# Conditioning columns as dot products on VectorE, bias rows by broadcast DMA, and another fill of TensorE's waits

**Trace summary.** One profiled execution on the slowest core, in us unless ns is written; L12 is line 12 of the kernel. 1 busy time (PEld: TensorE's weight loads), 2 busy tenths in 40 slices (PEclk: granted clock), 3 DMA queues, 4 the chain that ended last, 5 costly groups with the idle time before them and its releaser, 6 DMA issues.

```text
span 262.9 us, 7026 instructions; the slowest of 8 cores (257.9 to 262.9 us)
## 1 busy us (share of the span) xinstructions
PE 230.3 (88%) x2825; PEld 160.1 (61%) x2825; DVE 142.1 (54%) x360; ACT 132.2 (50%) x199; POOL 75.0 (29%) x180
## 2 busy tenths in 40 slices
PE   7598769999999999989998899997886588988886
PEld 6347434455756578678787786776674134466655
DVE  4675979976772161531724543824563996054240
ACT  2345236477469634375478656364440059822541
POOL 6149321325123020130305816222164222020020
PEclk9999999999799995999999999999999869999999
DMA  5677405122110140240000000000043000000000
GB/s 99 186 174 194 135 3 141 54 56 55 48 47 3 49 109 7 56 116 2 0 2 0 1 0 2 0 2 2 4 117 96 0 2 3 3 0 2 2 0 20
DMA packets 10548, 11.81 MB, mean 45 GB/s; under 512 B 2196, under 2 KB 7557, under 8 KB 10518
## 3 DMA queue, kind: packets, MB, share of 16 engines
q10 hardware_dynamic: 3024, 5.93, 8.3%
q1 hardware_dynamic: 6310, 3.76, 5.6%
q0 software_dynamic: 1184, 1.68, 2.3%
HBM read 6.90 MB, written 0.13 MB: 27 GB/s over the span
## 4 chain that ended last, share of the span: by engine, by line
PE 58%; DVE 16%; ACT 9%; issue 8%; DMA 5%; POOL 2%; POOLq 0%; ACTq 0%; DVEq 0%
PE bank L1326 8%; DVE mx L993 6%; PE bank L1387 4%; PE bank L1299 3%; PE bank L1364 3%; PE bank L1338 3%; PE bank L1304 3%; PE bank L1265 3%; PE bank L1268 2%; DMA qs<-mrow 2%; PE bank L1517 2%; PE bank L1480 2%; PE bank L1417 2%; PE bank L1213 2%; DVE xf L1006 2%
## 5 line engine op out<-in xcount | busy, mean ns | idle before, releaser
L746 ACT ACTIVATE pr<-bank 128x1024 f32<-128x1024 f32 x48 | 47.1, 1025 | 32.6 <-PE bank L1304 21.8
L993 DVE TENSOR_REDUCE mx<-bank 128x2 f32<-128x1024 f32 x48 | 56.0, 1216 | 13.6 <-PE bank L1268 9.1
L591 POOL TENSOR_TENSOR rstd<-var,eps_pow 128x2 f32<-128x2 f32 (+1 forms) x17 | 11.1, 655 | 76.5 <-DVE var L953 76.5
L1517 PE MATMUL bank<-ones 128*128 128x128 f32 x182 | 27.2, 286 | 1.0 <-DVE mx L993 1.0
L1517 PEld LDWEIGHTS bank<-ones 128*128 128x128 f32 x182 | 24.0, 198 | 4.1 <-DVE mx L993 2.5
L1326 PE MATMUL bank<-pr,va 128*32 128x256 f32 x384 | 24.9, 384 | 0.3 <-ACT pr L746 0.2
L1006 DVE TENSOR_REDUCE xf<-bank 128x8 f32<-128x616 f32 x16 | 12.0, 793 | 24.2 <-PE bank L1343 18.3
L1030 DVE TENSOR_TENSOR x<-x,bank 128x128 f32<-128x128 f32 (+1 forms) x15 | 5.2, 349 | 26.6 <-PE bank L1508 13.9
L1326 PEld LDWEIGHTS bank<-pr,va 128*32 128x32 f32 x384 | 10.5, 109 | 9.5 <-issue 2.7
L1364 PE MATMUL bank<-qx,kblk 32*77 32x128 f32 x320 | 12.3, 289 | 2.9 <-DVE xmtb L1013 1.6
L1299 PE MATMUL bank<-mask_k,identb 64*64 64x512 bf16 x64 | 12.8, 393 | 2.1 <-DMA qs<-mrow 1.9
(11 more groups left out here) (263 smaller groups left out, 483.0 us busy)
## 6 DMA issues: line engine op xcount, KB each, us to landing
held_last_w<-last_w ACTq DMA_DIRECT2D x4, 358.0 KB, 3.2
ks<-qp POOLq DMA_DIRECT2D x16, 64.0 KB, 2.4
ks<-qp SPq DMA_DIRECT2D x12, 64.0 KB, 3.0
qs<-qp SPq DMA_DIRECT2D x12, 64.0 KB, 2.7
held_late_w<-late_w ACTq DMA_DIRECT2D x2, 320.0 KB, 3.2
va<-setup_m ACTq DMA_DIRECT2D x2, 320.0 KB, 3.0
ks<-setup_o ACTq DMA_DIRECT2D x2, 298.5 KB, 3.3
qs<-qp POOLq DMA_DIRECT2D x9, 64.0 KB, 2.6
```

The costliest lines, as they stand in the source:

```text
L591: pool.tensor_tensor(rstd[s][:, i:i + n_], var[s][:, i:i + n_], eps_pow[:, 0:1].to_broadcast([P, n_]), ALU.pow).then_inc(pool_done, 1)
L746: act.activation(pr[:, at:at + 2, :], wide(k), ACT.Exp, scale=SCALE).then_inc(act_done, 1)
L993: dve.tensor_reduce(dst[:, :, g, qb], b[:, :, :], AX.X, ALU.max).then_inc(dve_done, 1)
L1517: pe.matmul(dummy[:, 0:P], ones[:, :], ones[:, :], start=True, stop=True)
```

**Timings so far.**

| what | value |
|---|---|
| time before (median of 2) | 265.85 us |
| the profiled execution: its time / its span | 264.73 us / 262.9 us |
| TensorE busy | 230.3 us (88%), 2825 matmul records |
| VectorE busy / ScalarE busy / GpSimd busy | 142.1 / 132.2 / 75.0 us |
| chain that ended last: TensorE / VectorE / ScalarE | 58% / 16% / 9% |
| mean granted TensorE clock, cores 0 to 7 | 0.947 to 0.974 |
| DMA packets, MB | 10548, 11.81 |

**Task.**

```python
mod = c @ adaLN_W + adaLN_b                        # layer 0: 9 columns of 128: shifts, scales, gates
x = x + g_msa * self_attention(ln(x) * (1 + sc_msa) + sh_msa)
x = x + g_x * cross_attention(...);  x = x + g_mlp * mlp(...)
# layer 1: experts, c joined to each token as a constant "anchor"
h = silu(concat([nx, evidence, c]) @ e_w1 + e_b1);  routed = sum(probs * (h @ e_w2 + e_b2))
x = x + gate * (routed @ out_w + out_b)
# layer 2: cross attention, scale and bias from silu(c) @ Wss_q, Wss_kv
# layer 3: silu(c) @ W_mod + b_mod gives 6 columns; self attention, cross attention, mlp
```

**Patch.** Of the 19 columns of `mod`, 12 (shifts and scales) and the 7 anchor columns become dot products on VectorE (`tensor_tensor_reduce`) of a transposed weight row with `c` broadcast to all partitions; two stay on TensorE (`mods`). The gates become rows: one matmul of `c`, broadcast, with the gate weights. The bias rows come by one DMA broadcast to 128 partitions instead of through matmuls; the value biases of three attentions go into the eviction `attn_t`. `e_w2` comes transposed from the host, so its transposes (`e2_t`) go. MERGE, BANK_OF and FILL_OF are new. The fills add up to 91 before and 390 after. Those of ten or more after: `mods` 15 and `ln_t` of lane 0 20 (lane 1 5, first `rope` 5), lane 0's first max step of layer 0 25 (13 before), its fourth 10, its first exp 13, lane 1's `attn_t` 14 and `ln_t` 14 after the cross attention, `ln_t` 14 ahead of layer 1, `l1_probs_t` 34, layer 3's first max 28 (13 before), its fifth 15, `ln_t` 14 and `attn_t` 12 in the tail.

```diff
+SUMS = ((3, 4, 6, 7), (9, 10, 11, 12), (13, 14, 16, 17))
+GATES = ((2, 5, 8), (15, 18))
...
-MODS_B = (("w_ada1", 7 * D), ("w_v0", D))
-SETUP_M = (("w_ssq", 2 * D), ("w_sskv", 2 * D), ("w_mod", 6 * D))
+MODS_B = (("w_sums0", 4 * D), ("w_gates0", 3 * D), ("w_v0", D))
+SETUP_M = (("w_sums1", 4 * D), ("w_sums2", 4 * D), ("w_gates1", 2 * D))
 SETUP_O = (("w_out", D), ("w_anchor", 7 * D), ("w_e2", 2 * E * D))
...
-LOADS = {"mods_b": 2, "rest_w": 3, "late_w": 2, "setup_m": 2, "setup_o": 3, "last_w": 5}
+LOADS = {"mods_b": 2, "rest_w": 3, "rows": 1, "late_w": 2, "setup_m": 2, "setup_o": 3, "last_w": 5}
...
-    "bias_rows": ("pe", "dve"), "anchors": ("pe", "dve"), "e2_t": ("pe", "act"), "e2_out": ("pe", "act"), "e2_bias": ("pe", "dve"),
+    "sums": ("dve",), "anchors": ("dve",), "e2_prod": ("dve",), "e2_out": ("pe", "act"), "e2_bias": ("pe", "dve"),
...
-    return of(0, ("mods", 0), ("ident_bf",), ("prep",), ("mods", 1), ("gates", 0), ("mlp_gates", 0), ("mods", 2),
-              ("anchors",), ("e2_t", 0), ("e2_t", 1), ("e2_out", 0), ("e2_out", 1), ("bias_rows",), ("e2_bias",), ("values_clear",), ("gates", 1), ("mlp_gates", 1))
+    return of(0, ("mods",), ("ident_bf",), ("prep",), ("sums", 0), ("gates", 0), ("mlp_gates", 0), ("sums", 1), ("sums", 2), ("gates", 1),
+              ("anchors",), ("e2_out", 0), ("e2_out", 1), ("e2_prod",), ("values_clear",), ("e2_bias",), ("mlp_gates", 1))
...
 FILL_OF = (
-    "000000000d00000040005000000000000000000000000000000000000000000000000000000000000000000000000000000000000000000000000000"
-    "00000030000000000000000001000000000020001000000000120000000000000000000000000000003000000300000000000013000005200d000000"
-    "300001100000000100000000000000000000002021005201000000000000310130000200")
+    "fk550008p00a0007006d6000000010000000600000000000000000000000000500000600000500000020000000000000000102000000000000000000"
+    "00000000000000000000000e0000e207050e50y000000000000000302000000010000000000800000050000000000000000011373s0000f645120410"
+    "000000031000000000000000000000000000e000000310000100c00462000000")
...
+                act.dma_start(cond_b[:, 0, :], io["cond_t"].rearrange("d a -> a d").to_broadcast([P, D])).then_inc(loaded_cond_b, 16)
                 act.wait_ge(loaded_cond, 16)
-                act.activation(cond[:, 1:2], cond[:, 0:1], ACT.Silu).then_inc(set_act, 1)
+                act.activation(cond[:, 1:2], cond[:, 0:1], ACT.Silu)
+                act.wait_ge(loaded_cond_b, 16)
+                act.activation(cond_b[:, 1, :], cond_b[:, 0, :], ACT.Silu).then_inc(set_act, 1)
...
+                def affine_of(n_, sh, sc):
+
+                    if n_ < 3:
+                        dve.tensor_scalar(affine[:, n_, 0:1], mod[:, sc:sc + 1], 1.0, cols[:, C_NW + n_:C_NW + n_ + 1], ALU.add, ALU.mult)
+                    else:
+                        dve.tensor_scalar(affine[:, n_, 0:1], mod[:, sc:sc + 1], 1.0, None, ALU.add)
+                    return dve.tensor_copy(affine[:, n_, 1:2], mod[:, sh:sh + 1])
+
+                def mods(k, s):
                     dve.wait_ge(loaded_mods, 16)
                     dve.wait_ge(pe_done, count("pe", k))
-                    first, last = ((0, 2), (2, 9), (9, NMOD))[part]
-                    ins = dve.tensor_tensor(mod[:, first:last], bank(k)[:, 0:last - first], mod_b[:, first:last], ALU.add)
-                    do(ins)
-                    if part < 2:
-                        for n_, (sh, sc) in (((0, (0, 1)),), ((1, (3, 4)), (2, (6, 7))))[part]:
-                            dve.tensor_scalar(affine[:, n_, 0:1], mod[:, sc:sc + 1], 1.0, cols[:, C_NW + n_:C_NW + n_ + 1], ALU.add, ALU.mult)
-                            ins = dve.tensor_copy(affine[:, n_, 1:2], mod[:, sh:sh + 1])
-                        if part == 0:
-                            ins.then_inc(dve_done, 1)
-                            return
+                    do(dve.tensor_tensor(mod[:, 0:2], bank(k)[:, 0:2], mod_b[:, 0:2], ALU.add))
+                    affine_of(0, 0, 1).then_inc(dve_done, 1)
+
+                def column(o, w_row, c, start):
+
+                    return dve.tensor_tensor_reduce(spent[:, :], w_row, cond_b[:, c, :], 1.0, start, ALU.mult, ALU.add, o)
+
+                def sums(k, s, part):
+
+                    name = ("mods_b", "setup_m", "setup_m")[part]
+                    dve.wait_ge(loaded_mods, 16)
+                    dve.wait_ge(loaded_later[name], 16 * LOADS[name])
+                    if part == 0:
+                        dve.wait_ge(loaded_cond_b, 16)
+                    else:
+                        dve.wait_ge(set_act, 1)
+                    for i, m in enumerate(SUMS[part]):
+                        do(column(mod[:, m:m + 1], w_sums[part][:, i, :], 0 if part == 0 else 1, mod_b[:, m:m + 1]))
+                    if part == 0:
                         for c in range(2):
                             dve.tensor_copy(affine[:, 3, c:c + 1], cols[:, C_GB + c:C_GB + c + 1])
                             dve.memset(affine[:, 6, c:c + 1], 1.0 - c)
+                    for of_ in (((1, 3, 4), (2, 6, 7)), ((4, 10, 9), (8, 12, 11)), ((5, 13, 14), (7, 16, 17)))[part]:
+                        ins = affine_of(*of_)
+                    ins.then_inc(dve_done, 1)
+
...
+                def gates(k, s, l):
+
+                    dve.wait_ge(loaded_later["rest_w"], 16 * LOADS["rest_w"])
+                    dve.wait_ge(loaded_later["rows"], 16)
+                    dve.wait_ge(pe_done, count("pe", k))
+                    n_ = len(GATES[l])
+                    do(dve.tensor_tensor(gate_row[l][:, :, :], blocks(bank(k)[:, 0:n_ * D], n_), row_of[:, R_GATE[l]:R_GATE[l] + n_, :], ALU.add))
+                    if l == 0:
+                        dve.tensor_tensor(g_o0[:, :], w_o0[:, :], gate_row[0][:, 0, :], ALU.mult)
+                        dve.tensor_tensor(g_co[:, :], w_co[:, :], gate_row[0][:, 1, :], ALU.mult).then_inc(dve_done, 1)
                     else:
-                        for n_, (sh, sc) in ((4, (10, 9)), (5, (13, 14)), (7, (16, 17)), (8, (12, 11))):
-                            dve.tensor_scalar(affine[:, n_, 0:1], mod[:, sc:sc + 1], 1.0, None, ALU.add)
-                            dve.tensor_copy(affine[:, n_, 1:2], mod[:, sh:sh + 1])
-                    g, m = G_MLP[part - 1], part - 1
-                    dve.tensor_scalar(mlp_b[:, m:m + 1], mod[:, g:g + 1], cols[:, C_B2 + m:C_B2 + m + 1], None, ALU.mult).then_inc(dve_done, 1)
-
-                def gates(k, s, l):
-
-                    dve.wait_ge(loaded_later["rest_w"], 16 * LOADS["rest_w"])
+                        dve.tensor_tensor(g_pr[:, :], w_pr3[:, :], gate_row[1][:, 0, :], ALU.mult)
+                        dve.tensor_tensor(g_bias[:, 0, :], row_of[:, R_PR3, :], gate_row[1][:, 0, :], ALU.mult).then_inc(dve_done, 1)
+
...
+                def anchors(k, s):
+
+                    dve.wait_ge(loaded_later["setup_o"], 16 * LOADS["setup_o"])
+                    dve.wait_ge(loaded_mods, 16)
+                    dve.wait_ge(loaded_cond_b, 16)
+                    for i in range(7):
+                        ins = column(anchor[:, i:i + 1], w_anchor[:, i, :], 0, cols[:, C_E1 + i:C_E1 + i + 1])
+                        if i < 6:
+                            do(ins)
+                    ins.then_inc(dve_done, 1)
+
+                def e2_prod(k, s):
+
+                    dve.wait_ge(loaded_later["setup_o"], 16 * LOADS["setup_o"])
+                    dve.wait_ge(loaded_mods, 16)
+                    for e in range(E):
+                        ins = dve.tensor_scalar(prod[:, e * D:(e + 1) * D], w_out[:, :], e_b2[:, e:e + 1], None, ALU.mult)
+                    ins.then_inc(dve_done, 1)
+
+                def e2_bias(k, s):
+                    dve.wait_ge(loaded_later["rows"], 16)
                     dve.wait_ge(pe_done, count("pe", k))
...
+                    dve.tensor_tensor(rt_all[:, :], bank(k)[:, E * D:E * D + E], held["rows"][:, NROW * D:NROW * D + E], ALU.add)
+                    dve.tensor_tensor(e2b[:, :, :], blocks(bank(k)[:, 0:E * D], E), row_of[:, R_OUT:R_OUT + 1, :].to_broadcast([P, E, D]), ALU.add).then_inc(dve_done, 1)
...
-                    for n, (wt, c, which) in enumerate(MODW[part]):
-                        ins = pe.matmul(b[:, n:n + 1], wt[:, c * D:(c + 1) * D], cond[:, which:which + 1], start=True, stop=True)
...
-                    for n, (c, wt) in enumerate(((C_V2, w_p2), (C_QKV3 + 2, w_pr3), (C_KVC + 1, w_cp3))):
-                        row(b[:, n * D:(n + 1) * D], n * D, D)
-                        ins = pe.matmul(b[:, n * D:(n + 1) * D], cols[:, c:c + 1].to_broadcast([P, P]), wt, start=False, stop=True)
-                    ins.then_inc(pe_done, 1)
...
-                    for i in range(7):
-                        pe.matmul(b[:, i:i + 1], w_anchor[:, i, :], cond[:, 0:1], start=True, stop=True)
-                    row(b[:, 7:7 + E], NROW * D, E)
```

(125 more changed lines are left out.)

77 lines of the change are left out of this document (17 added, 60 removed).

**Estimate beforehand.** TensorE's in-order queue was taken to bound the stages where the change acts. Dummies +30 us, less 8 of the 10 us of setup, less 4 us for a steadier clock: +18, so 283 us, range 268 to 303.

**Outcome.** The kernel now needs 17.5% more time.

The changed kernel takes 310.9 us against 264.8 us before: ratio 1.175, 95% interval 1.170 to 1.180. It is 46 us slower; the direction was forecast, the time lies above the range.

The account below looks back on a forecast made before the run.

Parts of the forecast that it names:

- the 299 new ones: Dummy matmuls added ahead of TensorE's steps: 0.24 us each, 72 us of TensorE queue, free only where a data wait outlasts them.
- 30 us of it unhidden: Dummies' cost over the whole kernel: +5 by the first score, +4 layer 0's scores, +12 cross/expert, +6 layer 3, +3 tail.
- a steadier clock: Granted TensorE clock, 0.93 in one stage before: steadier with more dummies, giving back 4 us.
- The start and layer 0: Dummies at the start and in layer 0: +5 us by the first score, then +4 us for layer 0's scores.
- the cross and expert stages: Cross and expert stages: 97 more dummies (23 us), half hidden behind ScalarE and VectorE chains, +12 us.
- less 8 of the 10 us of setup: Setup matmul records on TensorE fall from 108 to 18: 10 us less queue work, 8 of it counted as saved time.
- The strongest way to the other side: Whole kernel: real gaps wider, nearly all dummies hide, clock stays up, setup's 10 us come off: 257 us; faster by over 2%: 0.09.

**Why the prediction was wrong in its size.**

**The main cause: dummy matmuls, 26 us of the 46.** The change raises the dummies ahead of TensorE's steps from 91 to 390. With the old 91 put back in the changed kernel, each ahead of the same step, the time fell from 310.9 to 284.8 us. Put into the old kernel, the new dummies made 316.1 us (one run) out of 263.6. They stand behind a step's wait for its bank and ahead of its work, in an in-order queue, so each is 0.24 us that only a longer wait for data can hide. In the changed kernel they are busy for 100.1 us instead of 27.2, and make up 26% of the chain.

**This part came out right in sum, in part by luck.** The prediction put the 299 new ones at 72 us of queue, 30 us of it unhidden, less 4 us for a steadier clock: 26 net, and 26.1 was measured. By the aligned traces of the changed kernel and of the one with 91 dummies, they cost 4.0 us by the first max (forecast 5), 10.9 by the end of lane 0's self attention (9), 16.2 by layer 3's first max (21), 24.8 at the end (30, before the clock's share). The start and layer 0 were close; the cross and expert stages cost 5.3 us and not 12. And the forecast was worked out from the trace of the old kernel, where the same dummies cost 52 us: that it met 26 hangs on the changed order, which it didn't look at.

Of the 73 us of added busy time 26 reached the end. The rest fell into waits or came back by the clock; how much by which isn't shown. The mean granted clock of the slowest core was 0.99 with 390 dummies, 0.92 with 91. Without any it was 0.83 on the slowest core and the time 292.9 us, worse than with 91. The Trainium skill, "TensorE: Matmul & The Clock Gate", section "Part 1: The HAM clock gate", says that "the default state is throttled, and activity releases the throttle". The traces agree. In the changed kernel, where dummies had run without a gap, the granted clock was 1.00 and the first rope pair took 0.60 us. With 91 dummies and 15 ahead of the first step it took 1.22 us behind idle times of 1.25 and 1.36 us, at a granted clock of 0.60.

**The step that failed: "less 8 of the 10 us of setup".** It took the rest of the change for a pure saving. With equal dummies the rest costs 21 us (284.8 against 263.6). Nor was too little work removed: as an estimate from the busy times of their groups in the two profiles, the setup matmuls that the change touches took 18 us before and 3 us after, so about 15 us left the queue where 10 were forecast. The diff's new MERGE string was not read as an order of work, though it is one. Three things came out of it, one of them from the way it was measured:

- *The order of the steps, with the banks that go with it, above all in layer 1: 11 to 16 us.* The anchors and the experts' setup come late in the new order, and lane 0's router and experts with them, behind all of lane 1's mlp and its layer 1 scores. Before, they filled TensorE while lane 1's norm went through VectorE and GpSimd. With the new operations back in the old order the time fell from 284.8 to 273.4 us. With only the steps of this stretch, and their banks, changed in the old kernel, the time rose by 13.8 us, to 278.4: TensorE stood 5.40 us for the norm and then ran at a mean granted clock of 0.67 for 10 us. In the changed order the seven dot products of the anchors also stand ahead of lane 1's softmax on VectorE. In the changed kernel with 91 dummies they fill 2.7 us, during which TensorE waits. What these 2.7 us cost by themselves wasn't measured. The first of the seven, the softmax's last operation, and TensorE's step behind it:

```profile
153.67 0.35 DVE L885 CUSTOM_DVE_ANT_0 spent<-ks,cond_b,held_mods_a 128x128 f32<-128x128 f32 x1
153.95 0.08 DVE L885 DVE_READ_ACCUMULATOR2_ANT anchor<- 128x1 f32 x1
...
156.52 0.32 DVE L1087 TENSOR_TENSOR es<-es,rs 128x154 f32<-128x154 f32 x1
...
156.99 0.68 PE L1423 MATMUL bank<-held_identity,es 128*77 128x128 f32 x2 [3.85 <-DVE es L1087]
```

- *The clearing of the lent buffer.* It now has to wait for the gate matmul of layer 3, whose weights lie in that buffer. In the old order, with the matmul just ahead of it, its memsets stood in front of lane 0's rstd; moving the matmul earlier gave 4.9 us, 273.4 to 268.5. In the changed kernel's own order this loss isn't there: with 91 dummies the clearing ends at 164.2 us, and GpSimd is idle for 2.62 us behind it. So these 4.9 us belong to the way that experiment was built: the order accounts for up to 16.3 us (284.8 to 268.5), and the change's operations in a good place cost 5 us and not 9.

- *The operations themselves: 5 us of loss (268.5 against 263.5, interval of the ratio 1.011 to 1.024) and not 8 of gain.* This is the changed kernel with the old dummies, the old order and layer 3's gate matmul early. The removed matmuls were worth something: by lane 1's statistics ahead of its mlp that kernel is 3.5 us ahead of the old one. It loses 3.8 us in lane 1's mlp stage, where TensorE waits 2.9 us for the products that VectorE now makes, in a stretch with a granted clock of 0.55. The setup matmuls that stood here had needed nothing from VectorE. Thirty dummies next to the places of the removed matmuls didn't help (269.3 us). At layer 3's first max the two kernels are level (203.8 and 203.5 us), so this stage takes back the gain and no more: the loss itself comes later, 2.1 us of it by the last residual, and its cause stays open. Whether an earlier place for the products would keep the 3.5 us wasn't tried.

**The strongest way to the other side**, that nearly all dummies hide and the setup comes off whole, fails in both halves: the new dummies alone added 52 us to the old kernel (one run), and with the old ones the rest of the change cost time in each of the three orders tried (284.8, 273.4 and 268.5 us).

**What to carry to other kernels.**

Price a step list by what each step lets the in-order queue do while another lane waits, before pricing the instructions that are added or removed: moving lane 0's experts behind lane 1's norm, with the banks that go with it, cost 13.8 us without changing one instruction's work. Dummy matmuls have an optimum that has to be measured, and on the order in which they will run: here none cost 8.1 us against 91, and 390 cost 26 us against 91 in the changed order but 52 us in the old one. Setup matmuls that need nothing from other engines are filler already; replacing them by a product on VectorE that TensorE then waits for turned filler into a wait of 2.9 us.

**What the runs showed of the hardware.**

- A memset on GpSimd held up a small VectorE operation beside it, though not every one. A scale of 2 elements in each partition that takes 0.17 us elsewhere took 1.45 us beside a memset of 1.38 us, and ended with it; in another run one of 1.68 us ended with a memset of 1.37 us in the same way. Beside the memset of 1.80 us just before, a product of two 128x128 tiles took 0.29 us and the statistics 0.48 us, as without one. The Trainium skill, "SBUF — State Buffer", section "SBUF: two separate sides", describes an exclusive lock on a port pair shared by the two engines, which only some VectorE operations take; the length of the stall, that of the memset, agrees with it.
- A dot product of 128 elements on VectorE was two instructions, 0.35 us and 0.08 us, 0.40 us from start to start: 2.7 us for seven.
- TensorE's rate rose and fell again within 2 us at the start: two records of 128 columns took 0.41 us at 10.22 us and 0.66 us at 11.99 us, with idle times of 1.25 and 1.36 us before them. The granted clock was 1.00 to 10 us and 0.60 from 12 to 20 us. In the kernel before, the transposes and ropes ran at the same slow rate up to 16 us while the granted clock in the profile's rows reads 1.00 there, so in the first microseconds these rows don't show the rate.
